# Twelve gather places, a bias folded into a residual, and constants loaded one stage sooner in a two-layer attention and expert kernel

## The edit

The gather ring gets twelve places in place of eight, with eight semaphores for their landing. The bias bo is no longer a product of TensorE in the sum of ps_p; GpSimd adds it to x2 in four instructions during the second attention. The constants of the middle stage are loaded by SyncE in the first attention, those of routing in the second attention; each set has a semaphore of its own.

```diff
 def layer0_attention(nc, ctx, io, mid, res, rows_dram):
...
+        for dst, src in mid.loads:
+            sp.dma_start(dst, src).then_inc(mid.landed, 16)
         sp.wait_ge(blank_set, 1)
         two_tiles(0)
...
         sp.wait_ge(cleared, 16 * TILES)
+        sp.wait_ge(mid.landed, 16 * len(mid.loads))
...
 def between_attentions(nc, ctx, io, mid, res, x2, v1, parts_dram):
...
     def _(sp):
-        for dst, src in loads:
-            sp.dma_start(dst, src).then_inc(consts, 16)
         for dst, src in tables:
             sp.dma_start(dst, src).then_inc(tables_in, 16)
...
     def _(pe):
         pe.wait_ge(ones_done, 2)
-        pe.wait_ge(consts, ALL)
...
     def _(dve):
-        dve.wait_ge(consts, ALL)
         dve.wait_ge(ones_done, 2)
...
 def layer1_attention(nc, ctx, io, tail, x2, v1, parts_dram, inter):
...
         place(-1, 0)
+        for dst, src in tail.loads:
+            sp.dma_start(dst, src).then_inc(tail.landed, 16)
         def batch(i):
...
         values(0, 0)
+        pool.wait_ge(tail.landed, 16 * len(tail.loads))
+        for g in range(4):
+            pool.tensor_tensor(x2[:, 8 * g:8 * g + 8, :], x2[:, 8 * g:8 * g + 8, :],
+                               tail.tiles["bo"][:, :].unsqueeze(1).to_broadcast([P, 8, D]), ALU.add)
+
         def batch(i):
...
 def output_and_experts(nc, ctx, io, tail, x2, inter, rows_dram, out):
...
         def _(sp):
-            for dst, src in loads:
-                sp.dma_start(dst, src).then_inc(consts, 16)
             for dst, src in expert_loads:
                 sp.dma_start(dst, src).then_inc(weights, 16)
...
                 pe.wait_ge(added, g)
-                for b in range(2):
-                    pe.matmul(ps_p[:, b * 512:b * 512 + 512], ones[0:1, :],
-                              bo[0:1, :].unsqueeze(1).to_broadcast([1, 4, D]), start=True, stop=False,
-                              skip_group_check=True)
                 pe.wait_ge(iT_done, g + 1)
                 for k in range(RT):
                     mm = pe.matmul(ps_p[:, k * P:(k + 1) * P], iT[:, k * P:(k + 1) * P], wo[:, :],
-                                   start=False, stop=True, skip_group_check=True)
+                                   start=True, stop=True)
...
-            pe.wait_ge(consts, ALL)
             pe.wait_ge(filled, 6)
...
             dve.tensor_copy(pad[:, TOKEN:TOKEN + 1].bitcast(I32), nowhere[:, :]).then_inc(pad_filled, 1)
-            dve.wait_ge(consts, ALL)
...
-        XR, ZR = 8, 4
+        XR, XS, ZR = 12, 8, 4
         xg = sb("xg", [P, XR, W])
...
-        x_in = [sem(f"x_in{k}") for k in range(XR)]
+        x_in = [sem(f"x_in{k}") for k in range(XS)]
...
         def landed(j):
-            return x_in[j % XR], 16 * (j // XR + 1)
+            return x_in[j % XS], 16 * (j // XS + 1)
...
                 pool.indirect_dma_start(xg[:, j % XR, :], None, rows_dram[:, :],
-                                        bass.IndirectOffsetOnAxis(source[:, j:j + 1], 0)).then_inc(x_in[j % XR], 16)
+                                        bass.IndirectOffsetOnAxis(source[:, j:j + 1], 0)).then_inc(x_in[j % XS], 16)
...
+class Constants:
+
+    def __init__(self, nc, ctx, name, shapes):
+        self.tiles = {k: ctx.enter_context(nc.sbuf_tensor(f"{k}_{name}", shape, F32)) for k, shape in shapes.items()}
+        self.landed = ctx.enter_context(nc.semaphore(f"{name}_landed"))
+        self.loads = []
+
+    def load(self, key, src):
+        dst = self.tiles[key]
+        self.loads.append((dst[:, :, :] if key == "wqk" else dst[:, :], src))
...
+        for key in ("ident", "wo", "gate", "rank", "before", "starts", "rowid"):
+            tail.load(key, io[key])
+        for key in ("bo", "rms"):
+            tail.load(key, io[key].to_broadcast([P, D]))
...
+        for key in ("bqk", "wqk", "wv", "ident", "w"):
+            mid.load(key, io[key])
+        for key in ("bout", "bv"):
+            mid.load(key, io[key].to_broadcast([P, D]))
```

More of the change, by code:

```diff
@@ L67, in pool_rsqrt, with layer0_attention @@
     return pool.tensor_tensor(y, y, power, ALU.pow)
-def layer0_attention(nc, ctx, io, res, rows_dram):
+def layer0_attention(nc, ctx, io, mid, res, rows_dram):
     def sb(name, shape, dt=F32):
@@ L873, in layernorm, with between_attentions @@
     return last
-def between_attentions(nc, ctx, io, res, x2, v1, parts_dram):
+def between_attentions(nc, ctx, io, mid, res, x2, v1, parts_dram):
     def sb(name, shape, dt=F32):
@@ L885, in sem @@
         return ctx.enter_context(nc.semaphore(name))
[L887 to L891, removed]
+    bout, bv, bqk, wqk, wv, ident, w = (mid.tiles[k] for k in ("bout", "bv", "bqk", "wqk", "wv", "ident", "w"))
     cos1, sin1 = sb("cos1", [P, N]), sb("sin1", [P, N])
-    ident = sb("ident_b", [P, P])
     ones = sb("ones_b", [P, P])
-    w = sb("w", [P, D])
     tern = sb("tern", [P, D])
@@ L911, in between_attentions @@
     ps = [ctx.enter_context(nc.psum_tensor(f"psb{k}", [P, 512], F32)) for k in range(8)]
-    consts = sem("consts_b")
     tables_in = sem("tables_in")
@@ L942, in between_attentions @@
     STEPS = 4
-    loads = [(bout[:, :], io["bout"].to_broadcast([P, D])), (bv[:, :], io["bv"].to_broadcast([P, D])),
-             (bqk[:, :], io["bqk"]), (wqk[:, :, :], io["wqk"]), (wv[:, :], io["wv"]),
-             (ident[:, :], io["ident"]), (w[:, :], io["w"])]
     tables = [(cos1[:, :], io["cos1"]), (sin1[:, :], io["sin1"])]
-    ALL = 16 * len(loads)
     block = ctx.enter_context(nc.Block())
@@ L1133, in _, with layer1_attention @@
         dve.memset(v1[:, :, :, D1:D1 + 1], 1.0).then_inc(ones_done, 1)
-def layer1_attention(nc, ctx, io, v1, parts_dram, inter):
+def layer1_attention(nc, ctx, io, tail, x2, v1, parts_dram, inter):
     def sb(name, shape, dt=F32):
@@ L1558, in _, with output_and_experts @@
         keep_o(LAST, ("o", "last"), B - 1, SPB - 1, 1)
-def output_and_experts(nc, ctx, io, x2, inter, rows_dram, out):
+def output_and_experts(nc, ctx, io, tail, x2, inter, rows_dram, out):
     def sb(name, shape, dt=F32):
@@ L1575, in output_and_experts @@
     NOWHERE = 1048576.0
[L1576 to L1584, removed]
+    ident, wo, rms, gate, rank, before, starts, rowid = (
+        tail.tiles[k] for k in ("ident", "wo", "rms", "gate", "rank", "before", "starts", "rowid"))
     ones = sb("ones_d", [P, P])
@@ L1593, in output_and_experts @@
     expert_of = sb("expert_of", [P, SLOTS], I32)
-    consts = sem("consts_d")
     weights = sem("weights_d")
-    loads = [(ident[:, :], io["ident"]), (wo[:, :], io["wo"]), (bo[:, :], io["bo"].to_broadcast([P, D])),
-             (rms[:, :], io["rms"].to_broadcast([P, D])), (gate[:, :], io["gate"]), (rank[:, :], io["rank"]),
-             (before[:, :], io["before"]), (starts[:, :], io["starts"]), (rowid[:, :], io["rowid"])]
     expert_loads = [(w1[:, :, :], io["w1"]), (w2[:, :, :, :], io["w2"]),
@@ L1602, in output_and_experts @@
                     (b2[:, :, :].rearrange("p e d -> p (e d)"), io["b2"].to_broadcast([P, E * D]))]
-    ALL, ALL_WEIGHTS = 16 * len(loads), 16 * len(expert_loads)
+    ALL_WEIGHTS = 16 * len(expert_loads)
     def route_and_scatter(ctx):
@@ L2148, in output_and_experts @@
             part(step)
+class Constants:
[6 more added lines that the diff above has]
+        self.loads.append((dst[:, :, :] if key == "wqk" else dst[:, :], src))
 def build(nc, io, out):
+    SLOTS = TILES + E - 1
     with ExitStack() as ctx:
@@ L2156, in build @@
         rows_dram = nc.dram_tensor("rows_dram", [PAD + P, W], F32, kind="Internal").ap()
+        tail = Constants(nc, ctx, "tail", {"ident": [P, P], "wo": [P, D], "bo": [P, D], "rms": [P, D], "gate": [P, E],
+                                           "rank": [P, E], "before": [P, P], "starts": [P, SLOTS], "rowid": [P, SLOTS]})
+        for key in ("ident", "wo", "gate", "rank", "before", "starts", "rowid"):
+            tail.load(key, io[key])
+        for key in ("bo", "rms"):
+            tail.load(key, io[key].to_broadcast([P, D]))
+        mid = Constants(nc, ctx, "mid", {"bout": [P, D], "bv": [P, D], "bqk": [P, 4], "wqk": [P, 4, D], "wv": [P, D],
+                                         "ident": [P, P], "w": [P, D]})
+        for key in ("bqk", "wqk", "wv", "ident", "w"):
+            mid.load(key, io[key])
+        for key in ("bout", "bv"):
+            mid.load(key, io[key].to_broadcast([P, D]))
         with ExitStack() as phase:
-            layer0_attention(nc, phase, io, inter, rows_dram)
+            layer0_attention(nc, phase, io, mid, inter, rows_dram)
         x2 = ctx.enter_context(nc.sbuf_tensor("x2", [P, TILES, D], F32))
@@ L2161, in build @@
         with ExitStack() as phase:
-            between_attentions(nc, phase, io, inter, x2, v1, parts_dram)
+            between_attentions(nc, phase, io, mid, inter, x2, v1, parts_dram)
         with ExitStack() as phase:
-            layer1_attention(nc, phase, io, v1, parts_dram, inter)
+            layer1_attention(nc, phase, io, tail, x2, v1, parts_dram, inter)
```

(2 more changed lines are left out.)

## The program it belongs to

```python
x = layernorm(x + local_and_global_attention(x) @ Wout + bout)     # 16 heads of 64
x = layernorm(x + x @ (ternary(w) * scale).T)
x = layernorm(x + softmax_attention(x) @ Wo + bo)                  # 16 heads of 8
x = layernorm(x + experts(x))                                      # 8 experts, top 1

def experts(x):
    xn = x * rsqrt(mean(x * x) + 1e-6) * rms_w
    scores = softmax(xn @ gate_w.T)
    e, s = argmax(scores), max(scores)
    return s * (silu(xn @ W1[e] + b1[e]) @ W2[e] + b2[e])
```

## The kernel as it stood

| what | us |
| --- | --- |
| median of 3 runs (lowest to highest) | 2537.79 (2536.19 to 2538.01) |
| profiled execution, its own time | 2534.41 |
| its span in the trace | 2532.6 |
| first attention, 0 to 1291 | 1291 |
| middle stage, 1291 to 1430 | 139 |
| second attention, 1430 to 2241 | 811 |
| routing and scatter, 2241 to 2363 | 122 (granted TensorE clock 0.53) |
| experts, 2363 to the end | 170 |
| one gather (L2001), median of 39 | 1.003 |

### One profiled run, no edit

One profiled execution on the slowest core, in us unless ns is written; L12 is line 12 of the kernel. 1 busy time (PEld: TensorE's weight loads), 2 busy tenths in 40 slices (PEclk: granted clock), 3 DMA queues, 4 the chain that ended last, 5 costly groups with the idle time before them and its releaser, 6 DMA issues. The chain is left out here.

```text
span 2532.6 us, 49965 instructions
## 1 busy us (share of the span) xinstructions
PE 2162.4 (85%) x15162; PEld 1450.3 (57%) x15162; DVE 1745.0 (69%) x4280; ACT 1274.4 (50%) x2668; POOL 1049.8 (41%) x1574
## 2 busy tenths in 40 slices
PE   3999999999999999999956489999999999976575
PEld 2787877877877777878733243333333333335343
DVE  3666666666766666666647589999989999724454
ACT  1555555555555565555521016676666667730232
POOL 3766756666666666666633300000000000014565
PEclk9999999999999999999967659999999999975799
DMA  3011110110110110110111331121121120021111
GB/s 120 24 46 36 31 45 27 41 45 23 44 45 23 44 45 22 45 45 22 45 48 66 84 50 18 20 34 19 24 29 19 24 29 2 2 116 46 55 49 34
DMA packets 102920, 100.43 MB, mean 40 GB/s; under 512 B 48309, under 2 KB 89144, under 8 KB 102176
## 3 DMA queue, kind: packets, MB, share of 16 engines
q1 hardware_dynamic: 98160, 87.60, 13.9%
q0 software_dynamic: 4656, 11.49, 1.5%
HBM read 48.53 MB, written 50.46 MB: 39 GB/s over the span
## 5 line engine op out<-in xcount | busy, mean ns | idle before, releaser
L1489 DVE TENSOR_REDUCE cmax<-ps_q 128x1 f32<-128x512 f32 x1024 | 640.3, 682 | 71.2 <-PE ps_q L1377 70.8
L1341 ACT ACTIVATE pT<-ps_t 128x1024 f32<-128x1024 f32 x512 | 495.9, 1023 | 291.1 <-PE ps_t L1394 291.0
L476 ACT ACTIVATE pr<-ps_s,nmax 128x320 f32<-128x320 f32 x512 | 265.5, 523 | 415.5 <-DVE nmax L765 414.1
L1377 PE MATMUL ps_q<-ka,qa 62*128 62x512 f32 x1024 | 396.9, 494 | 53.9 <-DMA ka<-parts_dram 27.1
L1377 PEld LDWEIGHTS ps_q<-ka,qa 62*128 62x128 f32 x1024 | 165.2, 191 | 390.7 <-DVE cmax L1489 328.8
L594 POOL TENSOR_SCALAR pr<-pr,prec 128x320 f32<-128x320 f32 x512 | 316.1, 629 | 0.0
L1314 POOL COPY vg<-v 128x36 f32<-128x36 f32 (+1 forms) x128 | 20.8, 221 | 695.4 <-PE ps_o L1405 695.1
L351 PE MATMUL ps_s<-KT,qT 128*128 (+1 forms) x2048 | 307.9, 277 | 0.0
L351 PEld LDWEIGHTS ps_s<-KT,qT 128*128 128x128 f32 x2048 | 283.1, 192 | 19.4 <-issue 13.0
L554 POOL TENSOR_TENSOR spare<-spare 128x1 f32<-128x1 f32 x321 | 104.9, 327 | 417.2 <-DVE prec L770 414.8
L1405 PE MATMUL ps_o<-pT,vg 128*32 128x512 f32 x2048 | 274.1, 607 | 0.5 <-ACT pT L1341 0.3
(11 more groups left out here) (246 smaller groups left out, 3418.3 us busy)
## 6 DMA issues: line engine op xcount, KB each, us to landing
rows_dram<-blank SPq DMA_DIRECT2D x32, 1032.0 KB, 5.7
gV<-gk_dram SPq DMA_DIRECT2D x66, 128.0 KB, 2.9
parts_dram<-part SPq DMA_DIRECT2D x16, 512.0 KB, 3.1
qa<-parts_dram SPq DMA_DIRECT2D x128, 64.0 KB
ka<-parts_dram SPq DMA_DIRECT2D x128, 64.0 KB
w<-in_w SPq DMA_DIRECT2D x2, 2048.0 KB, 10.5
xT<-in_xT SPq DMA_DIRECT2D x34, 64.0 KB, 4.8
b<-in_b SPq DMA_DIRECT2D x1, 2048.0 KB, 17.2
```

The source lines that it names most:

```text
L476: e = act.activation(pr[:, p % 2, a * KEYS:(a + 1) * KEYS], ps_s[p % 2][:, a, 0:KEYS], ACT.Exp, bias=nmax[:, p % 2, a:a + 1], scale=1.0, a ...
L1341: act.activation(pT[:, step % 2, 2 * k:2 * k + 2, :], ps_t[k][:, :, :], ACT.Exp, scale=SCALE1).then_inc(t_exp, 1)
L1377: pe.matmul(ps_q[bank(s, (kind, c))][:, :], qa[r, hg, a // 2, k * P:(k + 1) * P], ka[r, hg, a // 2, h * 512:(h + 1) * 512], start=True, st ...
L1489: dve.tensor_reduce(cmax[:, a, k, h:h + 1], ps_q[bank(s, (kind, c))][:, :], AX.X, ALU.max, negate=True).then_inc(unit_read, 1)
```

## Expected

It took all three places to lie on the path that sets the end, with GpSimd's own work bounding the expert loop. About 3 us, 14.7 us and 26.5 us summed to 44 us: 2494 us, range 2485 to 2508.

## Timing with the edit

The edit saved 1.8% of the run time.

The changed kernel takes 2490.72 us (median of 4 runs, 2488.17 to 2491.77) against 2537.65 us for the kernel before, a ratio of 0.9815 with a 95% interval of 0.9801 to 0.983: about 47 us, 1.9%, faster. The spans of the two profiled executions differ by 46.2 us (2532.6 and 2486.4).

| block | before, us | after, us | difference |
| --- | --- | --- | --- |
| first attention | 1291.54 | 1291.94 | +0.40 |
| middle stage | 146.35 | 142.89 | -3.46 |
| second attention | 802.98 | 802.97 | -0.01 |
| routing and scatter | 122.31 | 106.58 | -15.73 |
| experts | 169.42 | 142.02 | -27.40 |

The account below looks back on a forecast made before the run.

Parts of the forecast that it names:

- the three places: Start of the middle stage, start of the expert stage with its bias products, and expert loop; sum 44 us saved.
- the bias term: TensorE's four bias products in routing: dropping them saves 2.5 us a group, 1.7 in one, 9.3 us in all.
- Loop: Expert loop: gathers stop waiting for the newest store, GpSimd's work sets a 3.1 us period against 4.0; 26.5 us saved.
- Early constants of routing: Start of the expert stage: with rowid loaded early, TensorE's transposes start near 2241.5, some 5.4 us sooner.
- Middle stage: Its start: with constants loaded before, GpSimd's memset of v ends last, at 1295.63 against 1298.83; about 3 us saved.
- The strongest way to the other side: Loads and sums delay second attention by about 50 us, loop keeps half its wait: about 2557 us; slower had 0.02.

## Review

### Why the prediction was right, and where single terms were off

The main cause of the 47 us is the wait of each gather for the store issued just before it, which the change removed. With eight places, the gather of a slot reuses the place whose row numbers the newest store still reads; GpSimd waited 32.5 us there in 30 gathers, and a slot took 4.0 us. With twelve places the wait is gone, a slot takes 3.11 us, and the expert block is 27.4 us shorter. With eight places put back alone the kernel took 2517.1 us against 2490.7, the wait was back at 32.7 us, and the expert block was 27.8 us longer. The rest came from routing, 15.7 us, and from the middle stage, 3.5 us.

The forecast was 2494 us (2485 to 2508) from a sum of 44 us; 46.9 was measured, and each of the three places gave about what was read from the profile. In the bias term, though, the agreement is partly luck: a step that was too large and a gain that was not forecast nearly cancelled.

- Loop: the step was that without the wait GpSimd's own work sets the period, 3.1 us a slot, which saves 26.5 us. It holds. In the trace after, GpSimd's gather (1.00), gap (0.30), store (1.00), power (0.6) and gap (0.2) follow one another without any other wait, but for the first and last few slots. The 0.9 us that the estimate lacked is a first wait that the waits view of the kernel before puts down to VectorE's write of yo and not to the store. The same 0.9 us stands beside the 32.7 us of the kernel with eight places and is in neither list with nine or twelve: it was the same wait under another name. The count fits too: with eight places 31 of the 39 gathers reuse a place, and 30 waits plus this one make 31.
- How many places: with nine in place of twelve the kernel took 2488.7 us and no gather waited for a store, the same as with twelve. A store lands 2.3 us after its issue (median of 39 in the trace), and with nine places a gather looks at a store that is one slot, 3.1 us, older. The Trainium skill, page "DMA: Bandwidth & Descriptors", section "Anatomy of one DMA — SWDGE (gpsimd) path", gives a transfer of GpSimd's queue about 2.0 us plus its bytes over 436 GB/s, most of the fixed part being the wait for the write's receipt; for the store's 64 KB that is an estimate of 2.15 us. The trace's median of 2.3 us lies close to that.
- Early constants of routing: the step was that the first transposes start 5.4 us sooner. They start 0.43 us after the block's first instruction against 6.04, so 5.6 us sooner. They also took 1.45 us in place of 1.97, which the forecast did not have, but with the same routing code they took 1.93 and 1.09 us in two other kernels (eight and nine places), so how much of these 0.5 us the change gave stays open. With the loads put back into the block alone, routing took 113.9 us against 106.6, and the whole kernel 6.0 to 8.0 us longer (against twelve and nine places); 1.2 of the 7.3 us come from that kernel's other order of loads.
- Bias product: routing projects in four groups, and the step was that the part of the product that ScalarE's copy of the transposed tiles (iT) does not hide is saved, 2.5 us in three groups and 1.7 in the second, whose product waits for VectorE's sum: 9.3 us. The three groups measure 2.1, 2.5 and 2.5 us (from the transposes or the sum before to the group's own sum, before less after, the first with the transposes' 0.5 us taken off). The second group is the mis-sized term, 2.8 us (from sum to sum 7.36 before, 4.58 after). Its projection started 2.5 us after the first group's sum began, where it had started 3.5 us after it: 1.0 us in place of the 1.7 forecast. And it took 2.02 us where it had taken 3.78, which the forecast left out with the words that little was to be expected from the granted clock. Without these 1.8 us the term would have come to 8.1 and not 9.9. The mean granted clock of the block rose only from 0.53 to 0.57, but this one projection ran at a granted clock of 1.00, the higher of the clock's two levels (2.4 GHz), and before at 0.50, the lower (1.2 GHz).
- The product put back: with this alone undone, routing took 115.1 us in the trace, 8.5 us more, and the whole kernel's median rose by 4.7 us (by 6.7 against the kernel with nine places, measured beside it), so the product alone is worth 5 to 9 us, a little less than the 9.3 forecast. In that kernel too the second projection was fast (2.05 us), and it started only 0.8 us after the copy.
- Why that projection was slow in the kernel before is not settled, and of that kernel there is one trace. In all five changed kernels, with the product or without it, with early constants or late ones, the second projection took 2.02 to 2.05 us. In the kernel before the clock had been high just ahead of it: the group's transposes ran at 1.00 (1.04 us) and the product behind them at a mean of 0.83, and at the start of the projection it was down to 0.50. With nine places the same transposes also ran at 1.00, in 1.04 us, and the projection, with no product before it, still ran at 1.00. So the product may have pushed the projection behind the fast stretch; this is not shown, since with the product put back alone the transposes ran at 0.50 and product and projection at 0.98 and 1.00.
- Middle stage: the step was that VectorE's start moves from the landing of w to the end of GpSimd's memset of v, about 3 us. VectorE started 4.12 us into the stage against 7.29, 3.2 us sooner, and the stage is 3.5 us shorter; in all five changed kernels it took 142.9 to 143.8 us, against 146.35. This part was read from the traces and not undone by itself.
- The strongest way to the other side was that nine loads and four sums ahead of the second attention's first turn would delay it by a whole turn, about 50 us. It did not happen: the block took 802.97 us against 802.98, since the sums (9.37 us) fell into a stretch in which GpSimd had been idle for 62 us.

### What to carry to other kernels

When an engine waits for a transfer that it issued itself just before, count how many slots lie between the issue and the reuse, and compare that time with the transfer's time to landing: here one more buffer was worth the whole wait, and three more on top added nothing. After it, sum the instructions of the engine that issues, gaps included, since that sum is the next period. Constants and additive terms can move into an earlier block where an engine is idle, and what this gives is read from the first instruction that waited for them, not from the loads' own times.

### What the runs showed of the hardware

GpSimd spends 1.00 us on each indirect transfer of 128 rows and has a gap of 0.30 us between two of them, so gather and store of a slot take 2.3 of its 3.1 us; how long they take to land (2.8 and 2.3 us) no longer counts once a gather looks at an older store. The same 16 products of the projection took 2.02 or 3.78 us as TensorE's granted clock stood (1.00 or 0.50). The clock shifts between kernels whose routing code is the same: after the same 1.35 us of rest, the block's first eight transposes took 1.45 us with twelve gather places, 1.93 with eight and 1.09 with nine, and the block as a whole 106.58, 106.36 and 105.64. So a single instruction's time in this block says little about a change. The early constants come out at 7.2 us with the product in place (122.31 less 115.08) and at 6.1 us without it (113.90 less 106.58, less the 1.2 us of the other order of loads), which is hardly more than this scatter apart.
